# A graph kernel's sums, scaled or rectified by ScalarE as it takes them out of PSUM

## Chip, core and metric

The kernel runs on one core of one Trainium2 chip. The metric is the device time of one execution in microseconds (us). Times below are of the kernel as it stood before the change.

## What is computed

Four graph layers stand behind one another over 50000 nodes of 64 features and 50000 edges; each begins with a layer norm and a rectification of the running result x, and ends with a sum onto x. Cut to what matters here:

```
h = relu(layernorm(x)); ei = both directions of the edges
w = deg_inv_sqrt[row] * deg_inv_sqrt[col]
x = x + mean(h, A h, A A h)                       # A: weighted sums over ei
h = relu(layernorm(x)); x = x + scatter of tanh messages of the edges
h = relu(layernorm(x))
h1 = relu((agg(h) + (1 + eps0) h) @ W0.T)         # agg: segment sum over dst
h2 = relu((agg(h1) + (1 + eps1) h1) @ W1.T)
x = x + (h1 @ Wm.T + h2) / 2
h = relu(layernorm(x))
n = relu([h, agg(h) / max(deg, 1)] @ W1 + b1)
out = x + [n, agg(n) / max(deg, 1)] @ W2 + b2
```

## The kernel before, in words

The nodes lie 392 to a partition. `acc` in SBUF holds 64 values for each of them, 25088 a partition, and is worked on in 49 chunks of 8 nodes a partition (512 values). The program is a row of stages with a meeting of all five engines (`end_phase`) between them. The preparation is followed by nine sum passes and, between them, edge work and five dense stages:

- passes 0 and 1 (table `t_g0`, run as one), then a stage of its own, `second_vector` and `second_sync`, that multiplies acc by `dinv2` and stores it as the table `t_g1`; passes 2 and 3 (`t_g1`, as one)
- dense 2 and the edge stage, pass 4 (messages, no gather); dense 3, pass 5; dense 4, pass 6; dense 5, pass 7; dense 6, pass 8
- a last stage, `last_vector` and `last_sync`: out = acc times `rdeg`, plus the bias `b_s2`, plus the residual `r_5`, in 28 pieces.

A pass (`Pass`, `pass_sync` to `pass_scalar`) adds rows of a table to the sums of 49 chunks. SP sends indices four batches ahead, POOL issues eight indirect gathers a batch (line 707), one of 128 rows each; DVE builds one-hot matrices (line 730); PE multiplies them with the gathered rows in groups of eight steps (line 755) into one of four PSUM banks. ACT puts a chunk's old value into its bank (`seed`, line 770) and, when the chunk's last group is done, copies the bank back to acc (`take`, line 776), after which it seeds the chunk four further on. What leads the work is the order of the edges by target; the sums of a chunk are complete before the pass ends, the last chunk's at its end.

A dense stage runs over the 49 chunks as a pipeline written out by hand (`over_chunks`: eight chunks of a prologue, a loop of four chunks a turn, nine chunks of an epilogue without a loop). DVE norms (lines 1290 to 1322: `center`, `normalise`, `variance`), PE turns the chunk (`turn`, line 1368), ACT copies it to SBUF (lines 1447 and 1449), PE multiplies it with the weights (line 1395), ACT evacuates the first product (line 1420), DVE forms the second output (`outputs`, lines 1336 to 1341). Dense 2 scales acc by `dinv3` first (line 1290), and has a tanh on ACT (line 1426) between two products of PE (1375, and 1390 for a bias). Dense 4 rectifies acc on ACT into `XIN` (line 1454); dense 5 halves and rectifies it on ACT into `RB` (line 1459) for DVE's add (line 1300); dense 6 scales acc on DVE into XIN (line 1327, `scale_in`), and DVE multiplies the second product by `maxdeg` (line 1341). SP issues all plain loads and stores (lines 1242 to 1263); in dense 6 it only stores.

Of the kernel before, what the change touches and what calls it, by code (L numbers as in the profile page):

```python
# [16 lines left out]
P = 128  # L17
# [34 lines left out]
def build_program(nc, x_in, src_in, dst_in, attr_in, consts32, consts16, weights, w2t, iiw,  # L52
# [20 lines left out]
    with ExitStack() as ctx:  # L73
# [3 lines left out]
        def sem(name):  # L77
# [67 lines left out]
        wide_stored, last_loaded, last_stored, loaded, stored1 = (  # L145
            [sem(f"{n}_{r}") for r in range(4)] for n in ("wide_stored", "last_loaded", "last_stored", "loaded", "stored1"))
        wide_made, last_step, last_made = sem("wide_made"), sem("last_step"), sem("last_made")
        v1_step, v1_done, v2_done, e_done = (sem(n) for n in ("v1_step", "v1_done", "v2_done", "e_done"))
        rstd_ready, relu_done, var_scaled = sem("rstd_ready"), sem("relu_done"), sem("var_scaled")
# [482 lines left out]
        BANK = CC * D  # L632

        class Pass:


            def __init__(self, k, side, table, idx=None):
                self.k, self.side, self.table, self.idx = k, side, table, idx
                self.key = (key_s, key_d)[side]
# [14 lines left out]
        counted = {"got": [0] * SLOTS_OF_ROWS, "staged": [0] * SLOTS_OF_ROWS}  # L654
# [105 lines left out]
        def pass_scalar(e, q):  # L760
# [23 lines left out]
            with e.Fori(0, (CHUNKS - BANKS) // BANKS) as i:  # L784
                for b in range(BANKS):
                    take(BANKS * i + b, b)
                    e.wait_ge(taken, q.c0 + BANKS * i + b + 1)
                    seed(BANKS * (i + 1) + b, b)
            for n in range((CHUNKS - BANKS) // BANKS * BANKS, CHUNKS):
                take(n, n % BANKS)  # L790
                if n + BANKS < CHUNKS:
                    e.wait_ge(taken, q.c0 + n + 1)
                    seed(n + BANKS, n % BANKS)

# [323 lines left out]
        WIDE = 28  # L1118
        WE = WIDE * D
        WIDES = COLS // WIDE  # L1120
        wide = [work[:, k * WE:(k + 1) * WE] for k in range(4)]

        def second_vector(e):
            for k in range(WIDES):
                wait_past(e, wide_stored[k % 4], 16 * (k // 4))
                nc.vector.tensor_tensor(wide[k % 4].rearrange("p (c d) -> p c d", d=D),
                                        acc[:, k * WE:(k + 1) * WE].rearrange("p (c d) -> p c d", d=D),
                                        dinv2[:, k * WIDE:(k + 1) * WIDE].unsqueeze(2).to_broadcast([P, WIDE, D]),
                                        ALU.mult).then_inc(wide_made, 1)

        def second_sync(e):
            for k in range(WIDES):
                e.wait_ge(wide_made, k + 1)
                e.dma_start(per_partition(t_g1)[:, k * WE:(k + 1) * WE], wide[k % 4]).then_inc(wide_stored[k % 4], 16)
            for r in range(4):
                e.wait_ge(wide_stored[r], 16 * ((WIDES + 3 - r) // 4))

        L7 = 14  # L1140
        LE = L7 * D
        L7S = COLS // L7
        last_in = [work[:, k * LE:(k + 1) * LE] for k in range(4)]
        last_out = [work[:, (4 + k) * LE:(5 + k) * LE] for k in range(4)]

        def last_sync(e):
            for k in range(L7S + 3):
                if k < L7S:
                    wait_past(e, last_made, k - 3)
# [532 lines left out]
```

## Time and profile before

| | us |
|---|---|
| median of 3 runs | 7992.89 |
| lowest and highest of them | 7982.98, 7994.33 |
| the profiled execution | 7984.97 |
| its span, first to last instruction | 7982.9 |
| PE, POOL, DVE, ACT busy in it | 5155.1, 4837.4, 3872.6, 1890.6 |

The profile is of one execution. PE is TensorE's matrix products, PEld its weight loads, DVE is VectorE, ACT ScalarE, POOL GpSimd, SP SyncE. Issuing a DMA does not count as busy time, but for POOL's indirect gathers. Shares are averages over stages with different limits, so each stage is read by itself.

### The profile page before, as it was taken

To read this page: it belongs to the slowest core of one execution; us is meant where nothing else is said; L and a number is where in the kernel's file an instruction comes from. 1 tells how busy PE (TensorE), PEld (TensorE's weight loads), DVE (VectorE), ACT (ScalarE), POOL (GpSimd) and SP (SyncE) were. 2 spreads that over 40 slices of the span, in tenths; PEclk is the share of its full clock that TensorE was granted. 3 is DMA by queue.
4 is the path that set the end of the run, shared out by engine and by line. 5 is a ranking of instruction groups with operands and counts; after the bars stand their busy time and mean duration, and the time that the engine had idled before them with its cause. 6 is when DMAs were issued, how large, how long until landed. Compare 5 with 4: busy or idle time off the path is not lost. (4 is left out here: it accounts for less than half of the span.)

```text
span 7982.9 us, 119130 instructions
## 1 busy us (share of the span) xinstructions
PE 5155.1 (65%) x24437; PEld 4214.4 (53%) x24438; DVE 3872.6 (49%) x7087; ACT 1890.6 (24%) x4476; POOL 4837.4 (61%) x5002
## 2 busy tenths in 40 slices
PE   5654545477775777779455558967776766777673
PEld 1211111366665666665333338956666665666663
DVE  9988888422223222248566664362232256223225
ACT  6600000011110111115455552161141133112110
POOL 5567777577775777764777770027717732770773
PEclk8866666555555555559666765585585568559555
DMA  0011111111112111124111111131151133111114
GB/s 20 0 34 42 38 41 40 34 27 27 27 27 85 27 27 27 27 55 151 38 38 38 38 38 45 36 128 27 27 192 31 27 98 119 27 27 67 27 27 141
DMA packets 339749, 397.28 MB, mean 50 GB/s; under 512 B 159072, under 2 KB 167008, under 8 KB 339360
## 3 DMA queue, kind: packets, MB, share of 16 engines
q1 hardware_dynamic: 189088, 264.64, 10.0%
q0 software_dynamic: 150528, 131.36, 8.9%
q14 instruction: 110, 0.90, 0.0%
q8 instruction: 23, 0.38, 0.0%
HBM read 211.57 MB, written 182.44 MB: 49 GB/s over the span
## 5 line engine op out<-in xcount | busy, mean ns | idle before, releaser
L755 PE MATMUL PS<-work 128*128 x14112 | 3110.8, 422 | 1213.4 <-DVEq L739 1213.4
L755 PEld LDWEIGHTS PS<-work 128*128 128x128 f32 x14112 | 3039.5, 332 | 1289.0 <-issue 1289.0
L730 DVE TENSOR_TENSOR work<-iota,PS 128x1024 f32<-128x1024 f16 x882 | 1076.8, 1221 | 3236.4 <-issue 1894.9
L707 POOL DMA_INDIRECT work<-t_g,work x1568 | 1479.6, 944 | 583.4 <-issue 477.3
L707 POOL DMA_INDIRECT work<-t_y,work x784 | 739.7, 944 | 936.0 <-DMA work<-idx_d 697.6
L776 ACT COPY acc<-PS 128x512 f32 x441 | 258.1, 585 | 3754.9 <-PE PS L755 3754.9
L707 POOL DMA_INDIRECT work<-t_s,work x784 | 739.7, 944 | 650.8 <-DMA work<-idx_s 412.5
L891 PE MATMUL PS<-vmix,work 128*128 128x192 bf16 (+1 forms) x2352 | 508.2, 379 | 346.0 <-ACT work L914 343.1
L546 PE MATMUL PS<-work,upper 128*128 128x392 f16 x782 | 349.4, 447 | 494.5 <-DVE work L411 487.8
L1395 PE MATMUL PS<-w_sb,work 128*128 128x128 f32 x3528 | 469.2, 286 | 155.3 <-ACT work L1449 113.0
L1395 PEld LDWEIGHTS PS<-w_sb,work 128*128 128x128 f32 x3528 | 422.5, 195 | 240.2 <-issue 88.9
L546 PEld LDWEIGHTS PS<-work,upper 128*128 128x128 f16 x782 | 79.1, 101 | 871.0 <-DVE work L411 871.0
L891 PEld LDWEIGHTS PS<-vmix,work 128*128 128x128 bf16 x2352 | 285.5, 134 | 423.2 <-ACT work L914 373.6
L602 POOL DMA_INDIRECT tab_s<-work x392 | 387.0, 987 | 188.6 <-issue 114.6
L602 POOL DMA_INDIRECT tab_d<-work x392 | 397.1, 1013 | 119.5 <-issue 114.6
L863 POOL DMA_INDIRECT work<-t_a,work x392 | 383.4, 978 | 135.3 <-issue 116.4
L979 DVE TENSOR_REDUCE work<-work 128x64 f32<-128x576 f32 x392 | 444.7, 1134 | 32.6 <-ACT work L920 18.7
L863 POOL DMA_INDIRECT work<-t_c,work x392 | 377.4, 963 | 130.1 <-issue 130.1
L411 DVE CUSTOM_DVE_ANT_0 work<-PS,work 128x392 f32<-128x392 f32 x784 | 435.5, 555 | 0.2
L549 PE MATMUL PS<-work,mats 128*128 128x392 f16 x784 | 355.2, 453 | 8.1 <-DVE work L397 8.1
L288 DVE TENSOR_SCALAR work<-iota,acc 128x392 bf16<-128x392 f16 x784 | 340.0, 504 | 4.0 <-PE PS L506 2.5
L506 PE MATMUL PS<-work 128*128 128x392 bf16 x784 | 235.6, 402 | 135.9 <-DVE work L288 102.9
(187 smaller groups left out, 4811.7 us busy)
## 6 DMA issues: line engine op xcount, KB each, us to landing
r<-work SPq DMA_DIRECT2D x147, 256.0 KB, 2.3
work<-r SPq DMA_DIRECT2D x147, 256.0 KB, 2.7
work<-t_g,work POOLq DMA_INDIRECT x1568
t_y<-work SPq DMA_DIRECT2D x98, 256.0 KB, 2.0
t_s<-work SPq DMA_DIRECT2D x98, 256.0 KB, 2.0
work<-in_x SPq DMA_DIRECT2D x49, 256.0 KB, 3.3
t_g<-work SPq DMA_DIRECT2D x49, 256.0 KB, 2.0
t_g<-work SPq DMA_DIRECT2D x14, 896.0 KB, 5.4
```

Of the source, the lines that this page charges most:

```text
L288: v.tensor_scalar(oh_m[h][s], iota16[:, 0:COLS], r_m[:, ds(t + s * ETILES, 1)], None, ALU.is_equal).then_inc(deg_oh, 1)
L411: v.tensor_tensor_reduce(picked[s], PS[:, 512 * s:512 * s + COLS], oh_c[s][u], 1.0, 0.0, ALU.mult, ALU.add, posf[:, s * G4 + u:s * G4 + u ...
L546: mm(PS[:, 512 * s:512 * s + COLS], upper16[:, :], oh_c[s][(u - 1) % G4], start=False, stop=False, skip_group_check=True)
L549: mm(PS[:, 512 * s:512 * s + COLS], lower16, oh_c[s][u], start=False, stop=True, skip_group_check=True).then_inc(rk_low, 1)
L602: e.indirect_dma_start(out=tabs[s], out_offset=bass.IndirectOffsetOnAxis(ap=row_i[c][:, s * G4 + u:s * G4 + u + 1], axis=0), in_=pring[s][ ...
L707: e.indirect_dma_start(out=rows[:, (k * BT + u) * D:(k * BT + u + 1) * D], out_offset=None, in_=q.table, in_offset=bass.IndirectOffsetOnAx ...
L730: nc.vector.tensor_tensor(onehot[w].rearrange("p (u k) -> p u k", u=GS), iota16[:, 0:P].unsqueeze(1).to_broadcast([P, GS, P]), key_bank(q) ...
L755: ins = nc.tensor.matmul(PS[:, ds(at[GS + u], D)], onehot[w][:, u * P:(u + 1) * P], rows[:, ds(at[u], D)], start=False, stop=True, skip_gr ...
L863: e.indirect_dma_start(out=out_[:, u * D:(u + 1) * D], out_offset=None, in_=table, in_offset=bass.IndirectOffsetOnAxis(ap=ends_at[h][:, k: ...
L891: ins = mm(out_, ht_r[par][:, (k // 2) * P:(k // 2 + 1) * P], vmix[:, k, c], start=(k == 0), stop=(k == 2))
L979: v.tensor_reduce(pre_r[slot][:, u * D:(u + 1) * D], zb_r[par].rearrange("p (b c) -> p c b", c=D), AX.X, ALU.add).then_inc(pre_ready, 1)
L1395: ins = mm(MULT[c.h][k][:, g * P:(g + 1) * P], src[:, g * P:(g + 1) * P], W[name], start=not biased, stop=True, skip_group_check=biased)
```

## The change

Four things are altered. (1) A pass can be given an end: when ACT takes a finished chunk it rectifies it (passes 5 and 6), or scales each of its eight nodes by a factor per partition in eight instructions of 64 columns (passes 3 and 7, into acc), or scales it into one of four buffers and issues its store itself (passes 1 and 8, to `t_g1` and `out`; pass 1 also copies the sums to acc as before). (2) The stage between passes 1 and 2 and the last stage go, each with a meeting of the engines. (3) Dense 2 no longer scales, dense 4 no longer rectifies and dense 6 no longer scales on the way in; dense 5 reads acc itself. In dense 4 and 6 PE turns acc directly, and its steps are written out for all 49 chunks in place of the loop. (4) Dense 6 loads `r_5` and adds it and the bias to the second product before the multiplication by maxdeg, so that the last pass's scaled sums are the result.

```diff
+            def __init__(self, k, side, table, idx=None, factor=None, keep=True, store=None, relu=None):
...
-            def take(n, b):
+            def take(n, b, round_):
                 done = e.value_load(chunk_done_at[q.part, ds(n, 1)], min_val=1, max_val=GROUPS_OF_STEPS)
                 e.wait_ge(group_done, done + q.g0)
                 e.sem_inc(issuing, 1)
-                e.copy(acc[:, ds(n * BANK, BANK)], bank(b)).then_inc(taken, 1)
+                def times_factor(out_, j):
+                    at = slice(j * D, (j + 1) * D)
+                    return e.activation(out_[:, at], bank(b)[:, at], ACT.Copy, scale=q.factor[:, ds(n * CC + j, 1)])
+
+                here = acc[:, ds(n * BANK, BANK)]
+                if q.store is not None:
+                    if not first_ones(n, BANKS):
+                        e.wait_ge(sums_stored[b], q.stored0[b] + 16 * round_)
+                        e.sem_inc(issuing, 1)
+                    for j in range(CC):
+                        ins = times_factor(scaled_sums[b], j)
+                    ins.then_inc(sums_scaled, 1)
+                if q.relu is not None:
+                    ins = e.activation(here, bank(b), ACT.Relu, scale=q.relu)
+                elif q.keep and q.factor is not None and q.store is None:
+                    for j in range(CC):
+                        ins = times_factor(here, j)
+                elif q.keep:
+                    ins = e.copy(here, bank(b))
+                if q.keep:
+                    ins.then_inc(taken, 1)
+                if q.store is not None:
+                    e.wait_ge(sums_scaled, q.scaled0 + n + 1)
+                    e.sem_inc(taken if not q.keep else issuing, 1)
+                    e.dma_start(per_partition(q.store)[:, ds(n * BANK, BANK)], scaled_sums[b]).then_inc(sums_stored[b], 16)
...
+            if q.store is not None:
+                for r in range(4):
+                    e.wait_ge(sums_stored[r], q.stored0[r] + 16 * ((CHUNKS + 3 - r) // 4))
...
-        def second_vector(e):
...
-        def second_sync(e):
...
-        def last_sync(e):
...
-        def last_vector(e):
...
                 if ph.k == 2:
-                    link(v.tensor_tensor(c3(here), c3(here), per_node(dinv3, n), ALU.mult))
...
-                    e.wait_ge(relu_done, n + 1)
...
-                    link(v.tensor_tensor(here, RB[c.r], A0[c.r], ALU.add))
+                    link(v.tensor_tensor(here, chunk_of(acc, n), A0[c.r], ALU.add))
...
-            def scale_in(c):
...
-                    v.tensor_tensor(c3(chunk_of(acc, c.n)), c3(MULT[c.h][1]), per_node(maxdeg, c.n),
+                    own = MULT[c.h][1]
+                    if ph.k == 6:
+
+                        link = linker(c.n)
+                        e.wait_ge(loaded[c.r], ph.l0[c.r] + 16 * (c.j + 1))
+                        link(v.tensor_tensor(XIN[c.h], own, A0[c.r], ALU.add))
+                        link(v.tensor_tensor(c3(XIN[c.h]), c3(XIN[c.h]), feat(b_s2), ALU.add))
+                        own = XIN[c.h]
+                    v.tensor_tensor(c3(chunk_of(acc, c.n)), c3(own), per_node(maxdeg, c.n),
                                     ALU.mult).then_inc(v2_done, 1)
...
-                    ins = nc.tensor.transpose(TURNED[c.h][:, g * P:(g + 1) * P], XIN[c.h][:, g * P:(g + 1) * P], ident)
+                    rows_ = XIN[c.h][:, g * P:(g + 1) * P] if ph.norm else acc[:, ds(c.n * CE + g * P, P)]
+                    ins = nc.tensor.transpose(TURNED[c.h][:, g * P:(g + 1) * P], rows_, ident)
...
-            over_chunks(e, step)
+            if ph.norm:
+                over_chunks(e, step)
+            else:
+
+                for n in range(-T, CHUNKS):
+                    step(Chunk(n, n % 4, n // 4))
...
-            def relu_in(c):
...
-            def relu_half(c):
...
-            6: plan(Phase(6, store2=(t_s2,), products=("s2a", "s2x"), vec=True, act=True)),
+            6: plan(Phase(6, load=r_5, store2=(t_s2,), products=("s2a", "s2x"), links=2, vec=True, act=True)),
...
+        ends = {1: dict(factor=dinv2, store=t_g1), 3: dict(factor=dinv3), 5: dict(relu=1.0), 6: dict(relu=0.5),
+                7: dict(factor=rdeg), 8: dict(factor=rdeg, keep=False, store=out)}
+        every = [Pass(k, side, table, idx, **ends.get(k, {})) for k, (side, table, idx) in enumerate(order)]
```

## Rows read from the trace of the kernel before

**Rows 1.** Engine totals of the span.
```profile
PE 5155.1 (65%) x24437; PEld 4214.4 (53%) x24438; DVE 3872.6 (49%) x7087; ACT 1890.6 (24%) x4476; POOL 4837.4 (61%) x5002
```

**Rows 2.** Busy time by stage: second pass; dense 2, 4, 5, 6.
```profile
core 0: us, PE busy (x) PEld busy (x) DVE busy (x) ACT busy (x) POOL busy (x), PEclk, DMA share, GB/s
2020.00:2500.00 480.00, 340.82 (x1541) 332.23 (x1542) 118.26 (x97) 55.07 (x94) 359.52 (x381) 0.50 0.15 27
...
3560.00:3760.00 200.00, 183.81 (x980) 114.98 (x979) 185.02 (x281) 108.75 (x205) 103.44 (x80) 1.00 0.48 160
5850.00:5980.00 130.00, 99.18 (x800) 90.04 (x800) 47.40 (x81) 65.02 (x121) 0.00 (x0) 1.00 0.73 243
6520.00:6690.00 170.00, 112.92 (x837) 95.36 (x836) 165.66 (x293) 101.19 (x210) 0.00 (x0) 1.00 0.57 191
7230.00:7370.00 140.00, 104.19 (x840) 94.55 (x840) 53.46 (x84) 48.22 (x84) 0.00 (x0) 1.00 0.21 79
```

**Rows 3.** Groups by line: count, busy us, mean ns of one, idle before.
```profile
L707 POOL DMA_INDIRECT work<-t_g,work x1568 | 1479.6, 944 | 583.4 <-issue 477.3 <-DMA work<-idx_s 106.1
...
L920 ACT ACTIVATE work<-PS,basis 128x64 f32<-128x64 f32 x1176 | 283.7, 314 | 134.7 <-PE PS L891 129.7 <-DVE work L979 2.5
```

**Rows 4.** Timeline between passes 1 and 2: start, us, engine, line, idle before.
```profile
2506.14 0.58 ACT L776 COPY acc<-PS 128x512 f32<-128x512 f32 x1 [9.89 <-PE PS L755]
2506.80 25.36 DVE L1126 TENSOR_TENSOR work<-acc,dinv 128x1792 f32<-128x1792 f32 x13 [6.63 <-ACTq L161]
...
2541.17 0.91 ACT L766 COPY PS<-key_s 128x512 f32<-128x512 f32 x2 [34.44 <-SPq L161]
```

**Rows 5.** Timeline of the span's end: last take, last DVE operation.
```profile
7885.29 0.58 ACT L776 COPY acc<-PS 128x512 f32<-128x512 f32 x1 [9.97 <-PE PS L755]
...
7978.87 1.09 DVE L1173 TENSOR_TENSOR work<-work 128x896 f32<-128x896 f32 x1
```

**Rows 6.** Timeline in the edge stage: gathers, a store, three scalings.
```profile
4018.94 0.61 DVE L988 TENSOR_TENSOR work<-work 128x448 f32<-128x448 f32 x1
4018.98 1.39 POOL L863 DMA_INDIRECT work<-t_a,work  x1 [0.30 <-issue]
...
4099.77 0.72 ACT L920 ACTIVATE work<-PS,basis 128x64 f32<-128x64 f32 x3
...
4109.06 0.33 SPq L846 DMA_DIRECT2D t_m<-work  x1
...
4110.30 0.95 POOL L863 DMA_INDIRECT work<-t_a,work  x1 [0.30 <-issue]
```

**Rows 7.** Dense 2: line 1290 (ns min/median/max) and, from the timeline, its end.
```profile
L1290 DVE TENSOR_TENSOR acc<-acc,dinv x49: 679/681/691, 3533.3 to 3771.1; - x40, 128x512 f32<-128x512 f32 x9
L1290 DVEq FUSED_REGOPS  x40: 65/93/123, 3555.5 to 3750.4; - x40
...
3784.82 1.12 PE L1390 MATMUL PS<-vecs,one_row 1*128 1x512 f32 x2 [0.34 <-ACT work L1426]
...
3789.57 1.12 PE L1390 MATMUL PS<-vecs,one_row 1*128 1x512 f32 x2 [0.78 <-ACT work L1426]
```

**Rows 8.** Timeline of dense 4 (start and end) and of dense 6.
```profile
5827.22 1.08 PE L1368 MATMUL PS<-c,work 128*128 128x128 f32 x4 [1.59 <-ACT work L1454]
...
5983.36 2.05 PE L1395 MATMUL PS<-w_sb,work 128*128 128x128 f32 x16 [0.68 <-ACT work L1449]
...
5986.53 2.05 PE L1395 MATMUL PS<-w_sb,work 128*128 128x128 f32 x16 [0.68 <-ACT work L1449]
...
7303.23 0.69 DVE L1341 TENSOR_TENSOR acc<-PS,maxdeg 128x512 f32 x1 [2.22 <-PE PS L1395]
...
7304.27 2.05 PE L1395 MATMUL PS<-w_sb,work 128*128 128x128 f32 x16 [0.85 <-ACT work L1447]
```

**Rows 9.** DMA issues by line: count, KB each, median us from issue to landing.
```profile
t_g<-work SPq DMA_DIRECT2D x49, 256.0 KB, 2.0
...
t_m<-work SPq DMA_DIRECT2D x56, 224.0 KB
```

More of the change, by code:

```diff
@@ L632, in build_program, with first_ones @@
         BANK = CC * D
+        scaled_sums = [work[:, (13 + k) * CE:(14 + k) * CE] for k in range(4)]
+        def first_ones(n, k):
+            return isinstance(n, int) and n < k
         class Pass:
-            def __init__(self, k, side, table, idx=None):
+            def __init__(self, k, side, table, idx=None, factor=None, keep=True, store=None, relu=None):
                 self.k, self.side, self.table, self.idx = k, side, table, idx
+                self.factor, self.keep, self.store, self.relu = factor, keep, store, relu
+                self.stored0 = list(counted["stored"])
+                for r in range(4):
+                    counted["stored"][r] += 16 * ((CHUNKS + 3 - r) // 4) * (store is not None)
+                self.scaled0 = counted["scaled"]
+                counted["scaled"] += CHUNKS * (store is not None)
                 self.key = (key_s, key_d)[side]
@@ L783, in pass_scalar, with four @@
                 seed(b, b)
-            with e.Fori(0, (CHUNKS - BANKS) // BANKS) as i:
+            def four(i):
                 for b in range(BANKS):
-                    take(BANKS * i + b, b)
+                    take(BANKS * i + b, b, i)
                     e.wait_ge(taken, q.c0 + BANKS * i + b + 1)
                     seed(BANKS * (i + 1) + b, b)
+            four(0)
+            with e.Fori(1, (CHUNKS - BANKS) // BANKS) as i:
+                four(i)
             for n in range((CHUNKS - BANKS) // BANKS * BANKS, CHUNKS):
-                take(n, n % BANKS)
+                take(n, n % BANKS, n // BANKS)
                 if n + BANKS < CHUNKS:
@@ L1322, in variance @@
                 v.tensor_reduce(stat[c.r][1], c3(SQ[c.h]), AX.X, ALU.add).then_inc(var_ready, 1)
-            def scale_in(c):
-                if not first_ones(c.n, 2):
-                    e.wait_ge(turned, ph.m0 + c.n - 1)
-                v.tensor_tensor(c3(XIN[c.h]), c3(chunk_of(acc, c.n)), per_node(rdeg, c.n),
-                                ALU.mult).then_inc(x_ready, 1)
             def outputs(c):
@@ L1449, in copy_turned @@
                     e.copy(XT[c.h], TURNED[c.h]).then_inc(turned_sb, 1)
-            def relu_in(c):
-                if not first_ones(c.n, 2):
-                    e.wait_ge(turned, ph.m0 + c.n - 1)
-                e.activation(XIN[c.h], chunk_of(acc, c.n), ACT.Relu).then_inc(x_ready, 1)
-            def relu_half(c):
-                if not first_ones(c.n, 4):
-                    e.wait_ge(centered, ph.ln0 + c.n - 3)
-                e.activation(RB[c.r], chunk_of(acc, c.n), ACT.Relu, scale=0.5).then_inc(relu_done, 1)
             def step(c):
```

101 lines of the change are left out of this document (24 added, 77 removed).

## The prediction

> **What bounds the kernel now.** I read the page's engine totals first, then busy time by stage, the grouped rows of the pass and edge lines, the timeline at both seams that the change removes, and the steady timeline of each dense stage. No engine is full over the whole span (PE 65%, POOL 61%, DVE 49%, ACT 24%) [rows 1], so the question is what sets the pace in each stage. In a pass it is POOL: one gather takes 944 ns [rows 3] and 0.30 us pass before the next is issued [rows 6], so 1.25 us, and 392 of them make 489 us a pass. In 480 us of the second pass ACT works 55 us and PE 341 [rows 2]: ACT is idle nine tenths of the time, which is the cover under which the change puts its new work. The seams are different: between the second and the third pass nothing runs but DVE and the stores, from the last take at 2506.14 to the third pass's first copy at 2541.17 [rows 4], and after the last take at 7885.29 DVE works alone to the end at 7982.9 [rows 5]. Dense 2 and 5 belong to DVE (185 of 200 us, 166 of 170), and in dense 2 PE is nearly as full (184 of 200); in dense 4 and 6 no engine is full, and PE's round trip with ACT sets the pace [rows 2].
>
> **The change part by part.** All sums are against the profiled execution, 7984.97 us, of which 7982.9 are the span.
>
> First seam. The 14 wide multiplications, their stores and one phase end go: 35.0 us from the last take to the next pass [rows 4]. What remains after the last chunk is eight scalings, one store, one phase end. For eight scalings of 64 columns out of PSUM the nearest row is line 920, the same operation with the same kind of scale: 314 ns each, three together in 0.72 us [rows 3, 6], so one starts 0.20 after the other and eight take 7 x 0.20 + 0.31 = 1.7. The trace has no transfer issued by ACT; SP's issue takes 0.33 [rows 6] and a 256 KB store lands in 2.0 [rows 9]. That is 4.1, and 4.7 if the copy into acc (0.58, [rows 4]) holds the issue up; with the phase end I take 4.5 (4.2 to 4.8). Gain 30.5.
>
> Last stage. 84 DVE instructions, 28 loads and 28 stores go, 97.6 us from the last take to the end [rows 5]. The same tail without the copy stands in their place: 4.2. Gain 93.4. Its three operations are not free elsewhere: the scaling goes to ACT in the last pass, residual and bias to DVE in dense 6 (below).
>
> The scaled takes inside passes 1, 3, 7 and 8. Eight scalings cost ACT 1.7 us in place of 0.58 for each of 49 chunks, in passes 1 and 8 with a store's issue (0.33). Queued behind them on ACT is the seed for the chunk four further on, and behind that DVE's release of PE's groups. A chunk comes every 489 / 49 = 10 us, so three chunks, 30 us, lie between a take and the first use of its bank; the extra 1.7 to 2.1 us are hidden by that. If the cover were gone it would cost 49 x 1.5 = 74 us a pass. The wait for a slot of the four store buffers looks 40 us back, against 2.0 for a landing. Only the last chunk's scalings show, where a dense stage waits for the pass: 1.1 us each after passes 3 and 7. The rectifying takes (passes 5 and 6) are one activation as the copy was; 0.1 each at the seam. Loss 2.5 altogether.
>
> The Trainium skill, Perfetto Trace Analysis, section Optimizing Scalar/DVE Operations, speaks against this form: each ScalarE instruction carries a fixed access overhead, so larger operations are better "if the engine is saturated". Here the trace agrees on the overhead (eight times 0.20 instead of 0.58), but ACT is not saturated; by the rule alone 196 takes would lose 1.1 us each, 216 us, by the rows only the few that end a pass.
>
> Dense 2. DVE loses one of seven operations a chunk (line 1290, 680 ns, [rows 7]). DVE's 281 instructions in 200 us are 40 chunks, 4.98 us each [rows 2]. At the end of the stage DVE has no more chunks to begin and PE alone sets the pace, through ACT's tanh: 4.75 us between two bias products [rows 7]. So the 0.7 us don't count; what counts is 4.98 less 4.75 and something for PE's waits in a loop (dense 4 pays 0.08 there, below): 0.16 x 48 = 7.7, and 0.7 in the fill. Gain 8.4, between 0 and 12.
>
> Dense 4. ACT's rectifying leaves, PE turns acc itself, unrolled. 800 PE instructions in 130 us are 40 chunks of 3.25 us [rows 2]; PE waits for ACT's copy of what it has just turned, which stays. Nothing of the steady pace was relu's. At the start PE waited 1.59 for the first rectified chunk [rows 8]; I take 0.8 of it (0 to 1.6). Where the code was already unrolled, at the stage's end, the pace is 3.17 [rows 8], 0.08 less; whether that is PE's loop or ACT's (which stays a loop) the rows don't say, so half of 40 x 0.08: 1.6 (0 to 3.2). Gain 2.4.
>
> Dense 5. ACT's halving leaves, one of DVE's waits with it, but DVE's work a chunk stays the same, and it fills 97% [rows 2]. Reading acc at a moving address may cost DVE up to the 0.09 that line 1290 pays a chunk for its registers [rows 7]; hidden under the operation before: 0 (loss up to 4).
>
> Dense 6. DVE loses one operation and gains two, each 0.69; three in a row from the time that it now starts its one (7303.23, [rows 8]) end some 2.3 us later, about 7305.5. PE needs that buffer two chunks further, at 7304.27 + 3.33 = 7307.6 (840 instructions in 140 us: 3.33 a chunk, [rows 2, 8]), so 2 us are left. SP's new loads stand in its queue ahead of the stores and wait for DVE; a store issued 2 us later still lands before ACT needs its buffer. Start and unrolling as in dense 4. Gain 2.4 (0 to 4.8).
>
> Sum: 30.5 + 93.4 - 2.5 + 8.4 + 2.4 + 0 + 2.4 = 134.6, so 7850.4 against the profiled execution. That one is 7.9 below the median of the runs shown (7992.89; the lowest is 7982.98), which would make it 7858.3; I take 7855.
>
> **Rivals.** One: the stores meet the gathers. Traffic out of ACT now runs beside POOL's gathers in two passes, 98 stores. If POOL had to wait for each to land, 98 x 2.0 = 196 us, the kernel would be slower: 8047. It decides at 134.6 / 98 = 1.4 us a store; below that it eats only part. Against it: in the edge stage stores of 224 KB [rows 9] are issued between gathers (4109.06), and the gather behind stays at 0.95 with 0.30 before it; the only long ones, 1.39, start while DVE adds two SBUF operands at line 988 [rows 6], and no such work is added to a pass. At those 0.45 a store the time is 7899. In the Trainium skill, DMA: Bandwidth & Descriptors, section Issuing engines are not separate DMA queues, it stands that transfers of SP, ACT and POOL run on the same 16 engines and interleave; by it each landing of rows could come later by a store. Rows 2 show those engines 15% busy in a pass and PE 139 us idle, so a late landing is caught up. Chance 2% for slower, 3% for the small one.
>
> Two: DVE becomes the bound of dense 6. If the three operations don't fit behind the products but stand in the round trip, 49 x 1.4 more, 69 us: 7924. For it: PE may not reuse a product's buffer before DVE's last of three operations, where one did. Against it: the buffers are double, and 2 us are left. 5%.
>
> Three: PE's unrolled code comes too slowly. One landing of 2.0 in every fourth of 98 chunks makes 49: 7904. Against it: the unrolled end of dense 4 runs faster, not slower, than its loop [rows 8]. 4%.
>
> Four: the change does not do what it says, the seams being replaced by other waits of like length (a store that lands late, ends of phases). That takes over 119 us, and no row shows a wait of more than 2 to 5 us there. 1%.
>
> **How the numbers follow.** The forecast has 85%. Its own bounds: with every unknown cost at its good end 7985 - 143 = 7842, with every one at its bad end and the highest run as base 7994 - 116 = 7878. Some scatter of the runs added, 7838 to 7884; the rivals stay outside with 15%. Some 0.2%, 16 us, is what a measurement of this kernel can tell from no change. Faster by more: forecast, the small form of rival one, two and three, 97%; within: 1%; slower: 2%.
>
> **What would show it.** After the last take of the second pass, the third should start within 5 us; the span should end some 4 us after the last scaling. Gathers should stay at 944 ns and passes at 489 us, or rival one holds. Dense 2 should take some 4.8 us a chunk with PE idle only at tanh; 4.3 would mean that the round trip was not the bound, 5 that DVE never was. Dense 4 and 6 should keep 3.2 and 3.3; a DVE release ahead of PE's products in dense 6 is rival two, gaps at equal distances in PE's rows rival three. I am wrong if ACT's takes are so long that seeds come late, which would show as DVE waiting for ACT in a pass.

## The result, and the profile after the change

The changed kernel takes 7849.23 us (median of 4 runs, 7844.39 to 7854.23), the kernel before 7992.98 in the same series: 0.9823 of it (95% interval 0.981 to 0.9835). The prediction was 7855, range 7838 to 7884, so both the direction and the range hold. The profiled execution takes 7844.39, its span 7842.6, against 7984.97 and 7982.9: 140.3 us of span went, where the sum said 134.6. Runs of one kernel lie in clusters some 10 us apart, so what follows is read stage by stage, between the starts of ACT's first copy of the keys in each pass.

| stretch (up to the start of the next) | before | changed | forecast | measured |
|---|---|---|---|---|
| preparation and pass 0 | 2017.47 | 2017.44 | 0 | 0.0 |
| pass 1 and what follows it | 523.70 | 492.84 | -30.5 | -30.9 |
| pass 2 | 502.52 | 502.34 | 0 | -0.2 |
| pass 3, dense 2, edge stage | 1790.78 | 1782.91 | -7.3 | -7.9 |
| pass 4, dense 3 | 489.17 | 488.99 | 0 | -0.2 |
| pass 5, dense 4 | 669.06 | 665.29 | -2.3 | -3.8 |
| pass 6, dense 5 | 714.69 | 714.71 | +0.1 | 0.0 |
| pass 7, dense 6 | 675.77 | 671.35 | -1.3 | -4.4 |
| pass 8 to the end | 599.74 | 506.73 | -93.4 | -93.0 |

The forecast column is the sum of the prediction with its 2.5 us for the takes put where they fall (1.1 each after passes 3 and 7, 0.1 after 5 and 6). Two rows carry 124 of the 140 us, and they came out within 0.4 each.

The engine totals of the changed kernel, to be laid beside [rows 1]:

```profile
PE 5150.8 (66%) x24437; PEld 4210.3 (54%) x24438; DVE 3766.1 (48%) x6989; ACT 2088.5 (27%) x5799; POOL 4815.0 (61%) x5002
```

ACT has 198 us more to do and the kernel is 140 shorter: the work went to where ACT was idle. Busy time by stage (us, busy time of each engine with its count, granted clock, share of the DMA engines, GB/s): the second pass, dense 2, 4, 5 and 6, as in [rows 2].

```profile
2020.00:2500.00 480.00, 340.77 (x1541) 332.18 (x1541) 118.14 (x97) 133.46 (x478) 359.67 (x382) 0.50 0.22 53
3530.00:3730.00 200.00, 185.68 (x1019) 121.71 (x1018) 170.72 (x254) 111.51 (x211) 88.77 (x85) 1.00 0.49 163
5810.00:5940.00 130.00, 102.04 (x820) 92.27 (x820) 48.49 (x83) 44.42 (x84) 0.00 (x0) 1.00 0.76 252
6480.00:6650.00 170.00, 112.43 (x832) 94.78 (x832) 165.71 (x292) 79.14 (x168) 0.00 (x0) 1.00 0.57 190
7190.00:7320.00 130.00, 99.08 (x798) 89.82 (x799) 82.47 (x120) 46.32 (x80) 0.00 (x0) 1.00 0.51 162
```

In the pass ACT's busy time rises from 55 to 133 of 480 us and POOL's 360 stay. In dense 2 DVE does the same chunks in less time, 171 of 200 us in place of 185; in dense 6 DVE works 82 of 130 us where it worked 53 of 140, which is the operations that came in, and PE's share does not fall. Dense 5 is the same.

The timeline between passes 1 and 2 (start, us, engine, line, idle time before), beside [rows 4]:

```profile
2506.30 1.74 ACT L789 ACTIVATE work<-PS,dinv 128x64 f32<-128x64 f32 x8 [8.32 <-PE PS L766]
2507.89 0.64 ACT L805 COPY acc<-PS 128x512 f32<-128x512 f32 x1
2508.15 0.34 ACTq L811 DMA_DIRECT2D t_g<-work  x1
...
2510.28 0.91 ACT L777 COPY PS<-key_s 128x512 f32<-128x512 f32 x2 [1.76 <-ACTq L161]
```

From the last take to the next pass it is 4.0 us, where 35.0 were. The store's issue did not wait for the copy's end (2508.15, the copy ends at 2508.53). The span's end, beside [rows 5]:

```profile
7838.28 1.75 ACT L789 ACTIVATE work<-PS,rdeg 128x64 f32<-128x64 f32 x8 [9.00 <-PE PS L766]
7840.13 0.34 ACTq L811 DMA_DIRECT2D out<-work  x1
```

The last eight scalings begin 4.3 us before the end of the span, at 7842.6; from the last take to the end it was 97.6.

### The profile page after: what moved, and what is told of

It reads as the page before. It is cut to its first block and busy times, and to the rows that moved or that the text cites. A ratio compares the mean times of both kernels' runs of the same rounds, so it can differ in the third digit from the quotient of the medians.

```text
span 7842.6 us, 121554 instructions
## 1 busy us (share of the span) xinstructions
PE 5150.8 (66%) x24437; PEld 4210.3 (54%) x24438; DVE 3766.1 (48%) x6989; ACT 2088.5 (27%) x5799; POOL 4815.0 (61%) x5002
## 5 line engine op out<-in xcount | busy, mean ns | idle before, releaser
L805 ACT COPY acc<-PS 128x512 f32 (+1 forms) x196 | 117.1, 598 | 1154.1 <-PE PS L766 1154.1
```

## Experiments

**The changed kernel once more.** It ran again in the series of the later experiments, so that these have something to be compared with.

> The changed kernel once more, on the chip on which e6_seams_back took 7983. If the seams are 124 us, as the starts of the passes say, it takes 7855 to 7860 here, with the clock rising late in dense 3 (some 40 us after the stage's begin) as in the other runs on this chip; if it takes 7849 as before, the two stages cost 134 in the runs that were not profiled, and 10 of it are unexplained.

Measured: 7861.81 (7858.30 to 7863.53), before 7996.28: 134.5 us between them, where the first series had 143.8 (7992.98 less 7849.23). Against what was expected it ran on another chip than the kernel with both seams back (below), so the two are compared by their distance to the kernel before in their own series: 134.5 here, 11.1 there (7994.47 less 7983.40). The difference is 123.4, where the starts of the passes say 123.9. So the seams are worth 123 to 124 us, and how the same program came to take 12.6 us longer in this series is read in the last section from its two profiled executions, as far as they show it. In what follows each kernel's stages are laid beside both executions of the changed kernel; the experiments "Dense 2 multiplies again" and "Both" ran in the series of the later one, all others on the other chip.

**Both seams back.** The stage between passes 1 and 2 and the last stage stand again, with their code, and dense 6 adds neither residual nor bias.

```diff
-        ends = {1: dict(factor=dinv2, store=t_g1), 3: dict(factor=dinv3), ...
-                7: dict(factor=rdeg), 8: dict(factor=rdeg, keep=False, store=out)}
+        ends = {3: dict(factor=dinv3), 5: dict(relu=1.0), 6: dict(relu=0.5), 7: dict(factor=rdeg)}
...
+            second_vector(e)
+            end_phase(e, "dve")
...
+            last_vector(e)
```

> The two stages that the change removed stand again (between passes 1 and 2, and the last one), passes 1 and 8 copy their sums into acc as before, and dense 6 no longer adds residual and bias; everything else is the changed kernel. Theory (the seams alone made 30.9 + 93.0 us, as the starts of the passes in the two traces say, and the three operations that moved into dense 6 are covered there): 7849 + 124 = 7973, and the distance from the last take of pass 1 to the first copy of pass 2 is 35 us again, the span's end 98 us after the last take. What is then left against the kernel before, 7993 - 7973 = 20, is the dense stages' (stage by stage I read 16). Rival (my sum: dense stages and takes together give only 10.7): 7982. Second rival (the three operations in dense 6 do cost something, say a third of an operation per chunk, 0.25 x 49 = 12): 7961, with dense 6 faster per chunk than the 3.27 of the changed kernel.

Measured: 7983.4 (median of 10), ratio to before 0.9986 (0.9976 to 0.9995), span of the profiled execution 7965.3, the shortest of the ten runs. Pass 1 and what follows takes 523.8 (changed 492.8), pass 8 to the end 598.5 (506.7): +30.9 and +91.8. From the last take of pass 1 to the next pass it is 35.0 us again, and 96.3 from the last take to the end, where 98 were expected. Dense 6 without residual and bias: pass 7 and dense 6 take 672.1, with them 671.3 and 670.6. So the additions of residual and bias are free where they stand now, and the second rival (7961) falls. The total lies at the 7982 of the first rival and not at the theory's 7973, which was reckoned from 7849. What is left for takes and dense stages together is 11 us by the medians and 16 by the table; the scatter is too large to say which of the two totals is right, and the stages have to be read for that.

**The hops back.** In dense 4 ACT rectifies into XIN again and in dense 6 DVE scales into a buffer again, while PE's steps stay written out.

```diff
-        ends = {..., 5: dict(relu=1.0), ..., 7: dict(factor=rdeg), ...
-                    rows_ = XIN[c.h][...] if ph.norm else acc[:, ds(c.n * CE + g * P, P)]
+                    rows_ = (XIN if ph.k != 6 else RB)[c.h][:, g * P:(g + 1) * P]
...
+            def scale_in(c): ...
+            def relu_in(c): ...
```

> The changed kernel, but passes 5 and 7 copy their sums as before, ACT rectifies a chunk into a buffer of its own in dense 4 and DVE scales it into one in dense 6, as before; PE turns that buffer and its steps stay written out for all 49 chunks. Theory: what the change gained in the pace of dense 4 and 6 (3.24 to 3.16 and 3.33 to 3.27 us a chunk) is PE's loop that went, so both paces stay at 3.16 and 3.27; the hop back costs 0.8 at each stage's start and gives 1.1 back where pass 7 ends: the span stays at 7842.6, within 1. Rival: it is the hop that went (a third operation on ACT, a second on DVE, one more handing over); then the paces return to 3.24 and 3.33 and the span is 3.2 + 2.8 longer, 7849.

Measured: 7856.48. Both numbers were missed, because the theory's base was the first execution of the changed kernel; beside the later one pass 5 and dense 4 take 666.7 (changed 666.3), pass 7 and dense 6 670.6 (670.6). PE in dense 4 and in dense 6 of the kernel with the hops:

```profile
5852.94 2.05 PE L1383 MATMUL PS<-w_sb,work 128*128 128x128 f32 x16 [0.68 <-ACT work L1442]
...
5856.10 2.05 PE L1383 MATMUL PS<-w_sb,work 128*128 128x128 f32 x16 [0.67 <-ACT work L1442]
...
7260.01 2.05 PE L1383 MATMUL PS<-w_sb,work 128*128 128x128 f32 x16 [0.78 <-ACT work L1440]
...
7263.28 2.05 PE L1383 MATMUL PS<-w_sb,work 128*128 128x128 f32 x16 [0.78 <-ACT work L1440]
```

3.16 and 3.27 a chunk, exactly the changed kernel's. So what the change gained in the steady part of these two stages is PE's code without a loop; that an operation on ACT or DVE is saved for each chunk brought nothing there.

**Dense 2 multiplies again.** One part undone: pass 3 copies, DVE scales.

```diff
-        ends = {1: ..., 3: dict(factor=dinv3), ...
                 if ph.k == 2:
+                    link(v.tensor_tensor(c3(here), c3(here), per_node(dinv3, n), ALU.mult))
...
-            2: plan(Phase(2, ..., links=2, act=True)),
+            2: plan(Phase(2, ..., links=3, act=True)),
```

> Pass 3 copies its sums again and dense 2 multiplies by dinv3 on DVE again; everything else is the changed kernel. Theory (DVE with seven operations needs 4.98 us a chunk, but begins the stage with a lead over PE, so the first 15 to 18 chunks still come every 4.74 us and only the rest every 4.98; the loop costs PE nothing in this stage): dense 2 about 30 x 0.24 = 7.3 longer, the last take of pass 3 1.1 shorter: 7849 + 6 = 7855. Rival (the step of my prediction: 4.98 all along and 0.08 a chunk for PE's loop): the changed kernel would then go at 4.82 and this one at 4.98 from the first chunk on, 48 x 0.16 = 7.7. The total can't tell these apart (7855 or 7856); the distances from tanh to tanh can.

Measured: 7859.57 in all, 2.2 below the changed kernel beside it, so the total shows nothing; the stretch of pass 3, dense 2 and the edge stage is 1789.85 in place of 1782.95, +6.9 where 6.2 were expected, and the passes of this execution happened to be shorter by 0.8 to 1.2 each. The distances from tanh to tanh decide: 4.74 or 4.75 for the first thirteen chunks after the first, then 4.86 once and 4.97 to 5.06 for 27, then 4.86 or 4.87 four times without the loop, and 4.74 at the end. In the kernel before, the same: 4.74 or 4.75 for 15 chunks, 4.79 once, then 4.96 to 5.06. In the changed kernel they are 4.74 from one end to the other, in the loop and behind it. PE in the later part of this kernel's dense 2, and then in the changed kernel's:

```profile
3723.10 0.66 PE L1350 MATMUL PS<-c,work 128*128 128x128 f32 x4 [0.43 <-DVE work L1293]
...
3728.07 0.65 PE L1350 MATMUL PS<-c,work 128*128 128x128 f32 x4 [0.42 <-DVE work L1293]
```

```profile
3641.92 1.12 PE L1371 MATMUL PS<-vecs,one_row 1*128 1x512 f32 x2 [0.34 <-ACT work L1412]
...
3646.66 1.12 PE L1371 MATMUL PS<-vecs,one_row 1*128 1x512 f32 x2 [0.34 <-ACT work L1412]
```

With the multiplication PE waits for DVE's norm (4.97 between the two turnings), without it for ACT's tanh (4.74 between the two bias products).

**Four stores for one.** In passes 1 and 8 ACT stores each chunk to three more tensors that nobody reads.

```diff
-                    e.dma_start(per_partition(q.store)[:, ds(n * BANK, BANK)], scaled_sums[b]).then_inc(...)
+                    for t in [q.store] + spare_t[q.k == 8]:
+                        e.dma_start(per_partition(t)[:, ds(n * BANK, BANK)], scaled_sums[b]).then_inc(...)
```

> The changed kernel, but in passes 1 and 8 ACT issues each chunk's store four times, three of them to tables that nobody reads: 294 stores of 256 KB more beside the gathers. Theory: POOL's issue does not wait for other transfers and late rows are caught up, so both passes keep their 502 us from start to start, gathers stay at 944 ns, and only the last chunk's three more stores show at each seam, some 1 to 2 us: span 7845 to 7847. Rival (the stores meet the gathers): at the 0.45 us a store seen before at another place it is 132 us longer, 7975; at a landing of 2.0 each 588 us.

Measured: 7866.37, 4.6 above the later run of the changed kernel. Pass 1 takes 496.3 (changed there 494.0), pass 8 510.4 (507.6). The gathers' mean is 946 ns in both. ACT at the first seam:

```profile
2512.11 1.75 ACT L790 ACTIVATE work<-PS,dinv 128x64 f32<-128x64 f32 x8 [8.01 <-PE PS L767]
...
2513.97 0.34 ACTq L813 DMA_DIRECT2D t_g<-work  x1
2514.33 1.46 ACTq L813 DMA_DIRECT2D spare<-work  x3
2518.17 0.91 ACT L778 COPY PS<-key_s 128x512 f32<-128x512 f32 x2 [3.83 <-ACTq L162]
```

The seam is 6.1 in place of 4.0, and from the last scalings of pass 8 to the end it is 6.4 in place of 4.3: three more issues and a later landing, once at the end of each pass. 294 stores of 256 KB more cost nothing beside the gathers. Rival one of the prediction needed 0.45 us a store for its small form; the two passes are 2.4 and 2.8 longer, of which their ends are 2.1 each, and the 1 us that is left is under 0.01 a store.

**More scalings.** Each scaled take makes its eight scalings four times (24 more, into a buffer that is not read), and in a second kernel six times (5 * CC more).

```diff
                 if q.factor is not None:
...
+                    for j in range(3 * CC):
+                        e.activation(spare[...], bank(b)[...], ACT.Copy, scale=q.factor[...])
```

> The changed kernel, but in passes 1, 3, 7 and 8 each take is preceded by 24 more scalings of 64 columns whose results are not used: ACT has 32 x 0.20 = 6.6 us of them a chunk, and with copy, issue and seed some 8.4 us of the 10.0 that a chunk takes. Theory: the cover is the whole distance between two chunks, so nothing shows but 24 x 0.20 = 4.9 us at each of the four ends of pass: 19.5 more, span 7862. Rival: what counts is how late the seed is for the chunk four further on, so that a share of the 4.9 shows at every chunk; with a tenth of it, 196 x 0.5 = 96 us more, 7939.

Measured: 7869.04. Pass 1 takes 497.9 (492.8 in the first execution of the changed kernel, whose gathers have the same 944 ns), pass 8 511.7 (506.7): 5.1 and 5.0 more, which is one last take. Ahead of a dense stage the last take shows in full too. PE's first turning comes 506.7 us after the start of pass 3 and 508.8 after that of pass 7, where the changed kernel's first execution has 502.0 and 503.9: 4.8 and 4.9 more. The turning that opens dense 6 in this kernel (its pass 7 starts at 6681.53), then in the changed one (6664.52):

```profile
7190.34 1.12 PE L1356 MATMUL PS<-c,acc 128*128 128x128 f32 x4 [6.96 <-ACTq L161]
```

```profile
7168.43 1.12 PE L1349 MATMUL PS<-c,acc 128*128 128x128 f32 x4 [1.96 <-ACTq L161]
```

The whole stretches with passes 3 and 7, 1784.8 and 674.0, are only 1.9 and 2.7 longer, but not because of the takes: what follows the last turning of dense 2 is 2.8 us shorter in this execution, and dense 6 is 2.3 shorter from its first turning to its last, since the granted clock rises there sooner (last section). 196 takes of 4.8 us more each, 940 us of ACT's time, cost one take at each of the four ends, 19.7 us, as the theory had it (19.5); the span is another 5 us above the first execution's, with 7.1 in dense 3 for its late clock and 3.0 in the preparation against the two gains just named. The Trainium skill's rule that the prediction weighed (Perfetto Trace Analysis, Optimizing Scalar/DVE Operations: larger operations "if the engine is saturated") holds with its condition: here the engine is not.

> As the run with 24 more scalings, with 40 more: 48 x 0.20 = 9.9 us a chunk, and with copy, issue, seed and waits some 11 to 12 us, more than the 10.0 of a chunk. Theory: ACT becomes the bound of the four passes; 1 to 2 us a chunk less the lead of some 25 us that four banks give, so 25 to 70 us a pass and 8 at each end: some 150 to 300 longer, 8000 to 8140. Rival (the seed's lateness counts from the first): as before in proportion, 196 x 0.8 = 160 and the ends, no step between the two runs but a straight line through 7842.6 and the run before.

Measured: 8194.45, 54 above the upper end. Pass 1 takes 591.8, pass 8 632.6, the stretches with passes 3 and 7 64 and 54 more. ACT in pass 1:

```profile
2300.41 8.29 ACT L797 ACTIVATE work<-PS,dinv 128x64 f32<-128x64 f32 x40 [0.52 <-issue]
2308.28 2.06 ACT L789 ACTIVATE work<-PS,dinv 128x64 f32<-128x64 f32 x8
2309.85 0.96 ACT L812 COPY acc<-PS 128x512 f32 x1
2310.50 0.34 ACTq L818 DMA_DIRECT2D t_g<-work  x1
2311.05 0.59 ACT L781 COPY PS<-acc 128x512 f32 x1 [0.23 <-ACT acc L812]
2312.68 8.29 ACT L797 ACTIVATE work<-PS,dinv 128x64 f32<-128x64 f32 x40 [1.05 <-issue]
```

12.27 us from chunk to chunk in these rows, the longest of every four; in pass 1 it is 11.6 to 12.3 once the loop runs, in passes 3 and 7, without copy and store, 11.0 to 11.5, against the gathers' 10. So ACT is the bound, the step is where it was expected, and a chunk costs what was expected too (11 to 12). What the theory had wrong is the lead: from the first chunk on they come 11.2 apart in pass 1 and 10.7 in passes 3 and 7, so nothing is to be taken off for four banks. In pass 8 every fourth chunk comes only after 14.5 to 15.1, with ACT idle some 4 us ahead of its scalings; why it does so there alone stays open. DVE now waits for ACT's seeds, 228 us of 400 in pass 1 (us in all, times, longest):

```profile
DVE work L741 <- ACT PS L781: 228.1, 32, 7.8
```

That is the prediction's own sign of being wrong. In pass 1 of the changed kernel this wait occurs once, for 0.4 us, as in the kernel before. In the changed kernel a chunk costs ACT 2.8 us busy (133 of 480, at 10 a chunk).

**Two more operations in dense 6.** Two additions of the same size per chunk on DVE, their results overwritten.

```diff
                     if ph.k == 6:
+                        for _ in range(2):
+                            link(v.tensor_tensor(RB[c.h], XIN[c.h], A0[c.r], ALU.add))
```

> Two more additions of the same size per chunk on DVE in dense 6, between the product and the two that the change put there (their results are overwritten). It asks from which point rival two of the prediction decides. Theory (what counts is the time that PE's second buffer leaves, 2.15 us in the changed kernel's trace, and behind that DVE's sum over a chunk): 5 x 0.71 = 3.55 us a chunk against a pace of 3.27; the 2.15 - 2 x 0.72 = 0.7 us left are used up within three chunks, and after that the stage goes at 3.55 to 3.6: 46 x 0.3 = +14 us. If the operations stood in the round trip itself: 49 x 1.45 = +71. If there is more cover than I see (a third buffer's worth): 0.

Measured: 7878.27. Pass 7 and dense 6 take 688.8, 17.4 to 18.2 more than in the changed kernel's two executions; every other stretch is within 2.2 of the later one. PE and DVE in dense 6 of this kernel, then PE in the changed one:

```profile
7263.68 0.68 DVE L1319 TENSOR_TENSOR work<-PS,work 128x512 f32<-128x512 f32 x1
7263.91 2.02 PE L1378 MATMUL PS<-w_sb,work 128*128 128x128 f32 x16 [1.19 <-ACT work L1408]
7264.40 0.69 DVE L1320 TENSOR_TENSOR work<-work,vecs 128x512 f32<-128x512 f32 x1
7265.13 1.42 DVE L1322 TENSOR_TENSOR work<-work 128x512 f32<-128x512 f32 x2
7266.73 0.69 DVE L1324 TENSOR_TENSOR acc<-work,maxdeg 128x512 f32 x1 [0.18 <-DVE work L1322]
7267.34 0.68 DVE L1319 TENSOR_TENSOR work<-PS,work 128x512 f32<-128x512 f32 x1
7267.57 2.02 PE L1378 MATMUL PS<-w_sb,work 128*128 128x128 f32 x16 [1.20 <-ACT work L1408]
```

```profile
7249.37 2.05 PE L1376 MATMUL PS<-w_sb,work 128*128 128x128 f32 x16 [0.78 <-ACT work L1433]
...
7252.64 2.05 PE L1376 MATMUL PS<-w_sb,work 128*128 128x128 f32 x16 [0.78 <-ACT work L1433]
```

3.66 a chunk, five operations of 0.73, in place of 3.27, and DVE's only idle time is 0.18 behind its own operation. So DVE binds by its sum over a chunk and not by its delay in the round trip, as the theory had it, with a pace a little above its 3.55 to 3.6. By that sum four operations, an estimated 2.9, would still have fitted, which no run tests, and rival two needed a fifth.

**Turning earlier.** What was left in dense 4 and 6 is PE's wait for ACT's copy of the chunk just turned; here PE turns a chunk sooner.

```diff
-            self.turn_at = 3 if k == 2 else 2
+            self.turn_at = 3 if k in (2, 4, 6) else 2
```

> In dense 4 and 6 PE turns each chunk one chunk earlier, so that ACT has a whole chunk's time for its copy of what PE turned; nothing else. Theory (PE's wait for ACT's copy, 0.68 to 0.85 us a chunk, is what sets these two stages, and it goes): the pace falls from 3.16 and 3.27 to PE's own work, 2.48 us a chunk (99.2 us for 40 chunks, 104.2 for 42): dense 4 up to 33 us shorter, dense 6 up to 38; the DMA engines, 73% busy in dense 4, would then be 93% busy, so I take half of it there: -16 and -35, 7849 - 51 = 7798, between 7775 and 7825. Rival (the two buffers between PE and ACT hold PE to the same round trip): no change, 7849, with PE's idle time now ahead of the turning.

Measured: 7782.76 (7781.89 to 7786.07), 0.9733 of before, inside the range expected and 15 below its middle. Dense 4's stretch falls to 639.4, dense 6's to 622.5 (changed kernel, later run: 666.3 and 670.6): -27 and -48, more than the -16 and -35 expected. PE in dense 6, then in dense 4:

```profile
7262.58 0.60 PE L1349 MATMUL PS<-c,acc 128*128 128x128 f32 x4
7263.02 1.95 PE L1376 MATMUL PS<-w_sb,work 128*128 128x128 f32 x16
7264.80 0.60 PE L1349 MATMUL PS<-c,acc 128*128 128x128 f32 x4
7265.24 1.95 PE L1376 MATMUL PS<-w_sb,work 128*128 128x128 f32 x16
```

```profile
5866.70 2.02 PE L1376 MATMUL PS<-w_sb,work 128*128 128x128 f32 x16
...
5870.13 2.02 PE L1376 MATMUL PS<-w_sb,work 128*128 128x128 f32 x16 [0.97 <-DVE acc L1312]
```

Dense 6 goes at 2.22 to 2.39 us a chunk (2.27 in the mean) with no idle time of PE: the sum of busy times, 2.48, was too high a floor, since the modelled ends of matmuls overlap the next start. In dense 4 PE now waits for DVE's outputs here and there. Behind that stand the stores: in 80 us of the stage (5830 to 5910, DMA engines 90% busy) DVE waits 39.6 us, in 31 waits, for the landing of a store from the buffer that it is to fill (columns as above):

```profile
DVE work L1309 <- DMA r<-work: 39.6, 31, 3.0
```

**The tanh earlier.** The same idea in dense 2: the products for tanh and the tanh one chunk sooner, with four buffers for its results. The cut below leaves out that PE's turning moves with them, and that in every dense stage with a loop the written-out beginning and end grew from 8 and 9 chunks to 12 and 13, which the expectation does not say.

```diff
-                if ph.k == 2 and exists(c.plus(2).n):
-                    pair_tanh(c.plus(2))
+                if ph.k == 2 and exists(c.plus(3).n):
+                    pair_tanh(c.plus(3))
...
-                e.activation(P1T[c.h], ...
+                e.activation(P1T[c.r], ...
```

> In dense 2 PE makes the products whose sum goes to tanh one chunk earlier, ACT takes the tanh one chunk earlier (four buffers for its results instead of two), and everything ahead of them moves one chunk too; nothing else. Theory (since the change dense 2 goes at the pace of PE's round trip with ACT's tanh, 4.74 us a chunk; DVE's six operations need 4.3): the pace falls to 4.3 to 4.45, 48 x 0.3 to 0.44 = 14 to 21 us shorter: about 7832. Rival A (DVE, not the round trip, sets 4.74): no change. Rival B (PE's own work, 4.5 to 4.6 a chunk, is next): -8 to -11.

Measured: 7844.24 (7838.22 to 7846.83), 0.9809 of before. The stretch with dense 2 is 1769.8 in place of 1783.0: -13.2; the stretches behind the preparation other than this one are within 1.6 of the changed kernel's later execution. Tanh follows tanh after 4.33 for about 22 chunks, then after 4.42 to 4.59. DVE in the later part:

```profile
3640.16 0.69 DVE L1292 SCALAR_TENSOR_TENSOR work<-work,st 128x512 f32<-128x512 f32 x1 [0.25 <-POOL st L1462]
...
3644.67 0.69 DVE L1292 SCALAR_TENSOR_TENSOR work<-work,st 128x512 f32<-128x512 f32 x1 [0.34 <-POOL st L1462]
```

4.51 from chunk to chunk on DVE, 0.25 to 0.34 of it a wait for POOL's root. While the distance is 4.33 PE has no idle time (3560 to 3620); later (3640 to 3700) its weight loads for the turning wait 8.2 us of 60 for DVE. So the round trip with ACT was the bound of dense 2 after the change (4.74), PE's own work is next (4.33), and once DVE has lost its lead, DVE at 4.5. The theory's -14 to -21 is just missed, and rival B's -8 to -11 too.

**Both.** The two moves together.

> The two moves of e8_turn_earlier and e9_dense2_tanh_earlier together: PE turns one chunk earlier in dense 4 and 6, and in dense 2 the products for tanh and the tanh come one chunk earlier. Theory (they lie in different stages and add): from the run with the earlier turning, 7782.8, the 13.2 go that dense 2 became shorter in the other one (1783.0 to 1769.8 between the starts of the passes around it, both with the late rise of the clock in dense 3): 7769.6, between 7762 and 7778, with PE without idle time in dense 2 and dense 6. Rival (what dense 2 gains is eaten before pass 4 begins, by the edge stage waiting for stores): 7783.

Measured: 7767.65 (7758.54 to 7769.90), 0.9715 of before (0.9701 to 0.9728), against 7861.81 of the changed kernel in the same series: 94 us less, and inside the range expected. The stretches are 1767.7 (dense 2), 641.2 (dense 4) and 621.2 (dense 6): the moves add. Its engine totals:

```profile
PE 5139.2 (66%) x24437; PEld 4210.3 (54%) x24438; DVE 3762.6 (49%) x6989; ACT 2092.2 (27%) x5799; POOL 4813.8 (62%) x5002
```

The engines' busy time is that of the changed kernel to 12 us each; only waits went.

## Why the prediction was right, and where its steps were not

**The seams** are right, in place and size: 30.5 and 93.4 forecast, 30.9 and 93.0 measured, and 30.9 and 91.8 when they are put back. The step that carried them was to price what remains (eight scalings, an issue, a landing) by the nearest rows: 4.5 and 4.2 forecast, 4.0 and 4.3 measured. The row of line 920 gave 1.7 for eight scalings and it is 1.74.

**The takes in the passes** are hidden, as argued from ACT's idle time: pass 2 at 502.3 has no scaling and stayed, pass 1 without its seam takes 488.9 and took 488.7, and the sign to the contrary, DVE waiting for ACT, is absent. The kernel with four times the scalings shows how much room there was, and that the last take of a pass shows in full. So the 1.1 each that I charged for passes 3 and 7 was right. In dense 6 it meets the 0.8 that I gave for the hop at the stage's start: PE's first turning comes 503.9 us after the start of pass 7, before 503.5, and with the hop back and the take a copy again 504.5 where the later execution has 504.9.

**Dense 2** came out at 7.9 with its take, 7.3 forecast, by two errors that cancel, which is luck. I took 4.98 a chunk from the middle of the stage for all 48; in truth the first 16 go at 4.74, because DVE enters the stage ahead of PE and loses 0.24 a chunk until the lead is gone (in the kernel before, DVE's multiplications of line 1290 come 5.00 apart in the mean from the sixth chunk on, while the tanh still come after 4.74), and six at the end at 4.74 to 4.87 again. That overstates the gain by 16 x 0.24 = 3.8 and a little. And I charged 0.08 a chunk for PE's loop in the changed kernel, which it does not pay here: its loop and its end both go at 4.74, where PE waits for the tanh anyway. That understates it by some 40 x 0.08 = 3.2. From the second tanh to the last the stage is 7.0 shorter, where I had 7.7. The row that I chose for the pace after the change (two bias products at the stage's end, [rows 7]) was right, 4.75 against 4.74; the loop did not have to be added to it.

**Dense 4 and 6** were mis-sized: 2.4 each forecast (1.3 for dense 6 with its take), 3.8 and 4.4 measured. The step was "half of 40 x 0.08", since the rows did not say whose loop cost it. It is PE's: with ACT's and DVE's loops kept and PE's steps written out, all of the 0.08 goes in dense 4 (3.24 to 3.16), and 0.07 in dense 6 (3.34 to 3.27), whether the hop is there or not. So the term is 3.2 and 2.8, not 1.6. With it and the take at 1.1 the sum gives 3.9 and 2.5, so 1.9 of dense 6's 4.4 are left over. Of that, 0.9 is behind the last turning, where the last store's landing lets pass 8 start 2.7 us after ACT's last copy in place of 3.6; the rest is not accounted for.

**Dense 5** at 0 is right.

**Rival one** (the stores meet the gathers) is refuted by four times the stores, with no gather longer. In the Trainium skill, DMA: Bandwidth & Descriptors, section Issuing engines are not separate DMA queues, it stands that such transfers interleave on the same engines; they do share them (the DMA share in the pass went from 0.15 to 0.22), and no run here shows it in the time. (The long gathers of the edge stage that stood behind its small form begin not only during line 988, a subtraction: of 48 over 1.3 us, 33 do, and 15 begin during the addition of line 984. Both are DVE operations between two SBUF operands, and a pass has neither.) **Rival two** (DVE in dense 6) has its threshold between three and five operations a chunk. **Rival three** is the opposite of what was found: code without a loop is faster here. **Rival four** is out, the seams being 4 us long.

**The base.** I moved the sum from the profiled execution towards the median, by 5 of 7.9 us, and the changed kernel's median is 4.8 above its profiled execution; so the 7855 is 6 above, of which 5.7 is the sum's (134.6 against 140.3). In both profiled executions the clock in dense 3 rose early, 9 us after PE's first turning in the kernel before and 5 us in the changed one, and pass 4 and dense 3 took 489.2 and 489.0, so this stage does not disturb the comparison. In the second series the medians are 134.5 apart and not 143.8. That the sum meets this to 0.1 is luck, with the errors of 1 to 4 us that stand in dense 2, 4 and 6; which of the two distances is the change's own stays open.

## What to carry to other kernels

An engine that is idle nine tenths of a stage takes eight small instructions in place of a large one at no cost but for the last ones of the stage, up to the point where its whole work for a chunk, issue and waits included, fills the chunk's time; a stage that existed only to do that work elsewhere is saved whole, less one last instruction and one landing. A pace read from the middle of a stage must not be multiplied by all of its chunks: an engine that begins with a lead hides its own bound until the lead is spent. Once such work is gone, look at which round trip is left: here the turning of a chunk, moved one place up in the order, was worth 27 and 48 us, against 8 for all that the change did in those two stages.

## What the runs showed of the hardware that I had not expected

The same program took 7842.6 and 7859.0 us of span in two profiled executions, and the trace shows where. In dense 3 the granted clock rises from 0.50 (1.2 GHz) to 1.00 (2.4 GHz) at different times. Windows of 10 us from some 4 us ahead of PE's first turning, in the first execution (columns as in [rows 2]):

```profile
5139.00:5149.00 10.00, 4.01 (x16) 3.24 (x16) 9.28 (x18) 5.64 (x10) 0.00 (x0) 0.53 0.45 166
5149.00:5159.00 10.00, 6.74 (x48) 5.49 (x48) 9.51 (x18) 9.37 (x21) 0.00 (x0) 1.00 0.47 177
```

and in the later one:

```profile
5147.00:5157.00 10.00, 5.15 (x21) 4.38 (x22) 9.31 (x18) 6.40 (x12) 0.00 (x0) 0.50 0.30 113
...
5177.00:5187.00 10.00, 7.99 (x34) 7.20 (x35) 7.39 (x14) 7.15 (x15) 0.00 (x0) 0.50 0.33 124
5187.00:5197.00 10.00, 7.22 (x42) 5.95 (x41) 8.24 (x15) 7.85 (x17) 0.00 (x0) 0.75 0.47 178
```

5 us after the first turning in the one, some 42 us after it in the other, with the same instructions ahead of it (a wait of 6.89 for DVE's first norm in both). Pass 4 and dense 3 take 488.99 and 496.7: 7.7 us. What decides it stays open. The rest is in the preparation, 3.4, and in the gathers, whose mean belongs to an execution as a whole:

```profile
L718 POOL DMA_INDIRECT work<-t_s,work x784 | 739.7, 943 | 646.3 <-DMA work<-idx_s 408.0 <-issue 238.3
```

```profile
L718 POOL DMA_INDIRECT work<-t_s,work x784 | 741.5, 946 | 644.6 <-DMA work<-idx_s 406.1 <-issue 238.5
```

Two or three ns on 392 gathers are 1 us a pass. The start of dense 6 differs too: the granted clock rises from 0.50 to 1.00 some 11 us after PE's first turning in the first execution, 7 in the later one and 5 in the run with four times the scalings, and the stage takes 161.8, 160.1 and 159.6 us from its first turning to its last. A difference of a few us between two runs of this kernel therefore means nothing before the stages are laid side by side; the run with the multiplication back in dense 2 was in all 2.2 us shorter, and 6.9 longer in the one stage that it changes.

That an engine's loop can cost 0.07 to 0.08 us a chunk in one stage and nothing in another was not expected either: it is paid in dense 4 and 6, where PE's round trip with ACT has nothing else in it, and not in dense 2, where PE goes at 4.74 in the loop and behind it and the wait for the tanh covers it.
